# Delta rule pipeline: own slot orders at both ends, products a slot later, routed parts over two slots

**Profiler page.** One profiled execution on the slowest core, in us unless ns is written; L12 is line 12 of the kernel. 1 busy time (PEld: TensorE's weight loads), 2 busy tenths in 40 slices (PEclk: granted clock), 3 DMA queues, 4 the chain that ended last, 5 costly groups with the idle time before them and its releaser, 6 DMA issues.

```text
span 3410.0 us, 60847 instructions
## 1 busy us (share of the span) xinstructions
PE 2961.2 (87%) x19872; PEld 2453.6 (72%) x19888; DVE 2508.1 (74%) x6373; ACT 2089.2 (61%) x4556; POOL 1798.8 (53%) x1913
## 2 busy tenths in 40 slices
PE   4999999745689999999999999999999999866763
PEld 3777777624468878888788887888888888655552
DVE  4566666574568878888788887887878878777766
ACT  2566556423457767777677776777777777544431
POOL 1111111133666767667676676766767667564332
PEclk9999999867889999999999999999999999977875
DMA  2000000013566565665656666566565665522211
GB/s 91 1 0 0 0 0 0 3 45 94 142 190 196 165 196 149 191 191 167 195 145 195 192 164 193 151 193 192 163 194 148 196 192 162 157 69 86 69 33 49
DMA packets 572120, 422.73 MB, mean 124 GB/s; under 512 B 228691, under 2 KB 475219, under 8 KB 571734
## 3 DMA queue, kind: packets, MB, share of 16 engines
q1 hardware_dynamic: 571862, 419.51, 42.3%
HBM read 276.39 MB, written 143.01 MB: 123 GB/s over the span
## 4 chain that ended last, share of the span: by engine, by line
PE 70%; DVE 12%; POOL 10%; ACT 4%; issue 3%; DMA 1%; SPq 0%; DVEq 0%; POOLq 0%; ACTq 0%
PE bank L1847 21%; PE bank L1898 14%; PE bank L1992 6%; PE bank L1697 5%; PE bank L1878 4%; PE bank L1903 4%; POOL oT L766 4%; PE bank L1672 3%; PE bank L1609 3%; PE bank L1682 3%; DVE acc L1433 2%; POOL acc L733 2%; PE bank L1886 1%; POOL inv L750 1%; PE bank L1982 1%
## 5 line engine op out<-in xcount | busy, mean ns | idle before, releaser
L733 POOL TENSOR_TENSOR acc<-acc,shifted 128x510 f32<-128x510 f32 x384 | 563.7, 1473 | 555.9 <-DVE acc L1433 554.9
L1433 DVE SCALAR_TENSOR_TENSOR acc<-bank,conv_w,acc 128x254 f32<-128x254 f32 (+1 forms) x1536 | 627.3, 470 | 73.0 <-ACT acc L960 68.2
L958 ACT ACTIVATE shifted<-bank,conv_w 128x255 f32<-128x255 f32 x768 | 367.1, 478 | 242.5 <-issue 214.6
L1847 PE MATMUL bank<-x_k,w_kq 128*128 128x256 f32 x2048 | 495.1, 386 | 6.6 <-DMA x_k<-xT_scratch 5.5
L960 ACT ACTIVATE acc<-bank,conv_b,conv_w 128x256 f32<-128x256 f32 x768 | 440.2, 573 | 0.0
L1847 PEld LDWEIGHTS bank<-x_k,w_kq 128*128 128x128 f32 x2048 | 372.6, 191 | 72.8 <-issue 27.4
L750 POOL TENSOR_TENSOR inv<-inv,outer 128x30 f32<-128x30 f32 (+14 forms) x480 | 302.6, 630 | 37.6
L1878 PE MATMUL bank<-kq 128*128 128x256 f32 x1024 | 274.0, 417 | 30.0 <-ACT kq L970 27.7
L1992 PE MATMUL bank<-w_o,oT 128*128 128x256 f32 x1024 | 258.9, 398 | 45.9 <-POOL oT L766 45.9
L1992 PEld LDWEIGHTS bank<-w_o,oT 128*128 128x128 f32 x1024 | 198.5, 199 | 91.5 <-issue 49.8
L650 POOL TENSOR_TENSOR frs<-fvar,half_neg 128x2 f32<-128x2 f32 (+1 forms) x27 | 20.6, 764 | 448.5 <-DVE fvar L1153 448.5
(11 more groups left out here) (235 smaller groups left out, 6496.7 us busy)
## 6 DMA issues: line engine op xcount, KB each, us to landing
abc<-decay_scratch SPq DMA_DIRECT2D x64, 512.0 KB, 5.9
L_scratch<-LM SPq DMA_DIRECT2D x64, 512.0 KB, 3.3
M_scratch<-LM SPq DMA_DIRECT2D x64, 512.0 KB, 6.4
q_scratch<-kq SPq DMA_DIRECT2D x64, 512.0 KB, 6.7
LTm<-L_scratch SPq DMA_DIRECT2D x64, 512.0 KB, 4.5
MTm<-M_scratch SPq DMA_DIRECT2D x128, 256.0 KB, 4.3
kqm<-q_scratch SPq DMA_DIRECT2D x64, 512.0 KB, 4.1
k_scratch<-knw SPq DMA_DIRECT2D x64, 258.0 KB, 4.8
```

Source lines behind the costliest of these rows:

```text
L733: pool.tensor_tensor(dst, dst, shifted[:, u % 2, :, 1:], ALU.add).then_inc(Z["sumk" if u < 4 else "sumv"], 1)
L958: act.activation(shifted[:, u % 2, i % 2, 1:], pj[:, 0:SEQ - 1], ACT.Copy, scale=conv_w[:, kind, bass.ds(head, 1), TAPS - 2:TAPS - 1].rear ...
L1433: dve.scalar_tensor_tensor(out=acc[:, kind, i, t:], in0=pj[:, 0:SEQ - t], scalar=wcol, in1=acc[:, kind, i, t:], op0=ALU.mult, op1=ALU.add) ...
L1847: mm = pe.matmul(dst[:, i * SEQ:(i + 1) * SEQ], w[:, k, head * DK:(head + 1) * DK], x[:, k, :], start=(k == 0), stop=(k == CT - 1))
```

**Starting point.**

| | before |
|---|---|
| median of 3 runs | 3418.53 us (3415.76 to 3811.71) |
| profiled execution, its time | 3411.89 us |
| profiled execution, its span | 3410.0 us |
| mean granted TensorE clock | 0.935 |
| TensorE busy | 2961.2 us, 87% |
| VectorE busy | 2508.1 us, 74% |
| ScalarE busy | 2089.2 us, 61% |
| GpSimd busy | 1798.8 us, 53% |

**Reference program.**

```python
q = _silu(_dwconv_causal(x @ Wq, conv_q_w, conv_q_b))   # same for k, v; KS = 4 taps
alpha = jax.nn.sigmoid(x @ Wa + ba); beta = jax.nn.sigmoid(x @ Wb + bb)
def step(S, inp):                     # k scaled by DK ** -0.5
    qt, kt, vt, at, bt = inp
    err = jnp.einsum('bhvk,bhk->bhv', S, kt) - vt
    S = at[..., None, None] * S - bt[..., None, None] * err[..., None] * kt[:, :, None, :]
    return S, jnp.einsum('bhvk,bhk->bhv', S, qt)
o = (o - mu) * jax.lax.rsqrt(var + 1e-05) * ln_w + ln_b
o = (o * jax.nn.sigmoid(x @ Wg).reshape(B, T, H, DV)).reshape(B, T, H * DV)
return o @ Wo
# feed-forward: normalise each token, score 64 tiles by signs, choose one,
# min and max per tile over all tokens, spline on 4 channels, add to x
```

**Modification.** In slots 0 to 7 each engine gets its own order, in which keys and products of step s - 1 are done in slot s, into banks 3 to 7, which are free there; slot 8 begins with those of step 7. From slot 64 on each engine gets another order, and a routed unit is examined in parts 0 to 2 in its own slot and in parts 3 to 5 in the next. The 12 parts of the block inversion get uneven shares. The middle slots keep their order. Bank waits are taken from a record of each bank's last tenant. In the diff below the engines come in the order SyncE, GpSimd, ScalarE, VectorE, TensorE.

```diff
-LEAD = 12
-ROUND = 8
+FILL = LAG_V
...
+def kq_bank(x, u):
+    return 4 + u if x < FILL else ring_bank("kq", u)
+
+
+def kT_bank(x):
+    return 3 if x < FILL else ring_bank("kT", 0)
 
...
 PIECES = 4 * BATCH - 4
+SHARE = (3, 3, 1, 1, 3, 3, 1, 1, 3, 3, 0, 0)
...
 def eliminations():
     cost = [(t, 0.5 + 0.0048 * t * (BLK - 1 - t)) for t in range(BLK - 2, 0, -1)]
     total, done, parts = sum(c for _, c in cost), 0.0, [[] for _ in range(PIECES)]
+    ends = [sum(SHARE[:i + 1]) / sum(SHARE) for i in range(PIECES)]
     for t, c in cost:
-        parts[min(int((done + c / 2) / total * PIECES), PIECES - 1)].append(t)
+        parts[next(i for i in range(PIECES) if done + c / 2 < ends[i] * total)].append(t)
         done += c
...
+                if s == FILL:
+                    store_n(s - 1), load_decays(s), store_l(s - 1), store_m(s - 1)
+                if s < FILL:
+                    if s > 0:
+                        store_n(s - 1)
+                    if s >= 0:
+                        load_decays(s)
                     load_xk()
-                if hn is not None:
-                    load_l()
-                if ph == 0:
-                    blocks()
-                if nn is not None:
-                    load_m1()
-                if fn is not None:
-                    load_xv()
-                if hn is not None:
-                    load_m0(), load_q()
...
+                else:
+                    if nn is not None:
+                        load_b1()
+                    if hn is not None:
+                        load_l()
+                    if ph == 0:
+                        blocks()
+                    if hn is not None:
+                        load_b0(), load_xg(), load_bn()
+                    if nn is not None:
+                        load_m1()
+                    if fn is not None:
+                        load_xv()
+                    if hn is not None:
+                        load_q()
+                    if ph == BATCH - 1:
+                        inverses()
+                    if hn is not None:
+                        load_n(), load_m0()
...
+                def first_scales():
...
-                if p is not None:
-                    add_shifted(0), add_shifted(1)
-                eliminate(0)
-                if p is not None:
-                    add_shifted(2), add_shifted(3)
-                eliminate(1)
-                if rt:
-                    add_normed(tiles1, *rt)
-                if n is not None:
-                    powers()
-                if f is not None:
-                    add_shifted(4), add_shifted(5)
-                if n is not None:
-                    gated(0), gated(1)
-                eliminate(2)
-                eliminate(3)
-                if pn is not None:
-                    injected(pn)
-                if rt:
-                    routed_part(tiles1, *rt)
+
+                if s == FILL:
+                    injected(s)
+                if s < FILL:
+                    add_shifted(0), add_shifted(1), injected(s), eliminate(0), add_shifted(2), add_shifted(3), eliminate(1)
+                    eliminate(2), eliminate(3)
+                elif s < STEPS:
...
+                else:
+                    eliminate(0)
+                    if f is not None:
+                        add_shifted(4)
+                    if rt:
+                        first_scales()
+                    if f is not None:
+                        add_shifted(5)
+                    eliminate(1)
+                    if n is not None:
+                        powers()
+                    if old:
+                        routed_part(tiles1, *old)
+                    if n is not None:
+                        gated(0), gated(1)
+                    eliminate(2), eliminate(3)
+                    if rt:
+                        add_normed(tiles1, *rt)
...
             scales(tiles1, g, w)
+            routed_part(tiles1, *drained(STEPS + LAG_N - 1))
             add_normed(tiles1, g, b, w)
             routed_part(tiles1, g, b, w)
...
+                def keys(x):
+                    act.wait_ge(Z["kTp"], past(x + 1))
+                    need(act, Z["st_n"], 16 * x)
+                    act.copy(knw[:, 0:HG * DK], bank[kT_bank(x)][:]).then_inc(Z["kn"], 1)
...
+                if s == FILL:
+                    keys(s - 1)
+                if s < FILL:
+                    tap(0), tap(1)
+                    if s > 0:
+                        keys(s - 1)
+                    tap(2), tap(3), silu(0), silu(1)
+                elif s < STEPS:
...
+                else:
+                    if n is not None:
+                        second_sweep(0)
+                    if f is not None:
+                        tap(4)
+                    if n is not None:
+                        second_sweep(1), second_sweep(2)
+                    if f is not None:
+                        tap(5)
+                    if h is not None:
+                        first_sweep(0)
+                    if n is not None:
+                        updates(1)
+                    if h is not None:
+                        first_sweep(1), first_sweep(2), gate(0), updates(0)
+                    if f is not None:
+                        silu(2)
+                    if h is not None:
+                        state()
+                    if n is not None:
+                        affine(0), affine(1)
+                    if h is not None:
+                        first_out()
+                    if f is not None:
+                        values(0), values(1)
+                    if h is not None:
+                        from_state(), gate(1)
+                    if rt:
+                        signs(tiles1, rt[0], rt[2])
...
-                c = Chain(dve, R["dv"], past(PER * g))
+                begin = (0, 2, 2, 3, 6, 9)[part]
+                c = Chain(dve, R["dv"], past(PER * g) if T is tiles0 else past(PER * SEQS) + linked[0] - begin)
+                c.n = begin
...
 
                 def routed(part):
-                    if not rt:
+                    unit = rt if part < 3 else old
+                    if not unit:
                         return
...
+                if s == FILL:
+                    decays(s - 1), products(s - 1, 0), products(s - 1, 1), products(s - 1, 2), products(s - 1, 3)
+                if s < FILL:
+                    if s > 0:
+                        decays(s - 1)
+                    conv(0), conv(1)
+                    if s > 0:
+                        products(s - 1, 0), products(s - 1, 1), products(s - 1, 2), products(s - 1, 3)
+                    conv(2), conv(3)
+                elif s < STEPS:
...
+                else:
+                    if n is not None:
+                        second_sweep(0)
+                    routed(0)
+                    if n is not None:
+                        second_sweep(1)
+                    if h is not None:
+                        off_blocks(0)
+                    if f is not None:
+                        conv(4)
+                    if n is not None:
+                        second_sweep(2)
+                    if h is not None:
+                        first_sweep(0)
+                    routed(3)
+                    if f is not None:
+                        conv(5)
+                    if h is not None:
+                        first_sweep(1)
+                    if n is not None:
+                        second_out(), spread()
+                    if h is not None:
+                        first_sweep(2)
+                    if n is not None:
+                        moments_of_out()
+                    routed(4)
+                    if h is not None:
+                        weighted(), off_blocks(1)
+                    if n is not None:
+                        normalise()
+                    routed(1), routed(5)
+                    if h is not None:
+                        second_rhs()
+                    routed(2)
+                    if n is not None:
+                        residual()
...
-            for part in range(6):
-                examine(tiles1, g, b, w, part)
+            old = drained(STEPS + LAG_N - 1)
+            examine(tiles1, g, b, w, 0)
+            examine(tiles1, *old, 3), examine(tiles1, *old, 4), examine(tiles1, *old, 5)
+            examine(tiles1, g, b, w, 1), examine(tiles1, g, b, w, 2)
+            examine(tiles1, g, b, w, 3), examine(tiles1, g, b, w, 4), examine(tiles1, g, b, w, 5)
...
+                def ring(kind, u, x):
+
+                    b = kq_bank(x, u) if kind == "kq" else kT_bank(x) if kind == "kT" else ring_bank(kind, u)
+                    if b in tenant:
+                        emptied(*tenant[b])
+                    tenant[b] = (kind, u, x)
+                    return bank[b]
...
+                if s == FILL:
+                    keys(s - 1), products(s - 1, 0), products(s - 1, 1), products(s - 1, 2), products(s - 1, 3)
```

(198 more changed lines are left out.)

333 lines of the change are left out of this document (167 added, 166 removed).

**After the run.** Change in run time: -3.6%.

| | before | after |
|---|---|---|
| median | 3417.15 us (3415.03 to 3811.71, 4 runs) | 3292.36 us (3288.16 to 3299.41, 4 runs) |
| profiled span | 3410.0 us | 3288.9 us |
| mean granted TensorE clock | 0.935 | 0.951 |

The ratio is 0.9639, 95% interval [0.9616, 0.9661]; it leaves out the one slow run of before, of 3811.71 us. The time lies 2.6 us under the range of the prediction; the gain of 125 us is well above the 75 that were forecast.

A forecast was written before the change was run, and what follows sets the result against it. It took a serial chain to bound the first slots, waits between unfilled TensorE and VectorE the last ten, and nearly full TensorE the middle. 43 + 30 - 5 + 7 = 75 us gained, so 3343 us, range 3295 to 3388 us.

The forecast's parts named there:

- four terms: Whole kernel: 43 us at the first slots, 30 in the last ten, 5 lost behind them, 7 in between.
- the first slots: First eight slots: products a slot later break the serial chain, 143 us for 191.5, 43 us gained net.
- The last slots: Last ten slots: new orders and routed parts not waiting within one slot take back a third of TensorE's idle, 30 us.
- The middle slots: Slots between both ends: shares that put light pieces between the adds give perhaps 7 us.
- TensorE is nearly full: Slots between both ends: TensorE has little idle time left, so perhaps 7 us to gain.
- case for "slower": 42 middle slots: heavy pieces' extra 3.5 us reach TensorE, 147 us, time 3490 us; slower by over 2% given 0.04.
- The loop of about 16 us: First eight slots: taps, convolution tail, add, two silu passes and key copy remain, about 16 us a slot.
- 5 for slot 8: Slot 8: pays some 5 us for the products it inherits.
- slots 4 to 6: GpSimd holds the loop there with adds, injection and block inversion: 19, 22 and 22 us.
- Behind the last slot: After the last slot: VectorE's parts 3 to 5 of the unit before are added, about 5 us lost.

**Why the prediction was right on the side and too small.**

The change made the kernel 3.6% faster (ratio 0.9639, interval [0.9616, 0.9661]; 125 us). The main cause is the ten last slots, 64 to 73: 64.9 us of the 121 in the profiled spans, gained because a routed unit no longer holds up VectorE's queue. (A routed unit is the routing of some finished tokens. It goes from VectorE to ScalarE for the signs, back to VectorE, to GpSimd for the picks, and back to VectorE.) The second cause, 42.5 us, is the uneven shares of the block inversion in the middle slots.

The prediction had forecast 75 us, 3343 us, with a range of 3295 to 3388 us. The side and the places of the gain were right, but the time of 3292.36 us lies just outside its range: it sized two of its four terms at less than half. That it came as near as this is partly luck, as a third term, the first slots, was 19 us too large.

**The last slots: forecast 30 us, measured 65.** This is the step that failed most. The prediction saw TensorE idle for 28% of some 350 us (over the whole 383 us it was 31%) and took back a third, with no reading of what the idle time waited for. The waits say it: VectorE stood 41.5 us for ScalarE's signs and 9.6 us for GpSimd's picks, ahead of the copies that TensorE's sweeps needed, and TensorE waited 57.8 us for these copies, 19.0 us after the change. VectorE works its queue in order: in the kernel with whole units and the new orders, VectorE stood 7.6 us for the picks, and the copy that TensorE waited for came 4.2 us later, when the rest of the unit was done. The Trainium skill (PSUM — Partial Sum Buffer, Engine vs sequencer instructions) has the queues of ScalarE, VectorE and GpSimd as strict FIFO. That kernel's timeline agrees.

Four kernels with the uneven shares price the two edits. Old orders with whole units took 391.5 us in these slots; with the split alone 349.8 (383.2 where one part of the unit stood behind the residual); with the new orders alone 377.3; with both 318.1. The split brings 42 us without the new orders and 59 with them, the orders 14 without the split and 32 with it. The two together are worth more than their sum of 56 us: 73. The kernel before took 383.0 us and not 391.5: with whole units the heavy inversion parts delay the picks of three slots, which VectorE waited 10 us longer for, so by these two traces the uneven shares alone would have cost some 8 us here, a cost that the split avoids. With the split, the new orders and twelve even shares these slots took 323.1 us, so 59.9 of the 64.9 us need no uneven shares.

Part of the 65 us may have come with the clock, granted at 0.80 before and 0.90 after in this stretch, where TensorE's busy time fell by 21 us; that was not tried apart. What ends the gain is probably VectorE, which is 92% busy after (291.5 of 318 us); no run shows it. A better estimate was to be had from the trace of before: VectorE was busy 265.8 us in these slots, so a stretch that VectorE fills is the floor, and it was over 100 us under the 383 measured.

**The middle slots: forecast about 7 us, measured 42.** The step that failed is "TensorE is nearly full". That is an average: call a slot's number modulo 4 its phase, and slots of phases 0 to 2 took 34.6 to 34.9 us, slots of phase 3 took 37.9. In phase 3 GpSimd did the last two parts of the block inversion ahead of the power for the output's normalisation; VectorE's scaling waited for it (13.9 us in 1130) and TensorE's transposes for VectorE (19.0 us), up to 2.4 us at a time, eight times in 1130 us. With twelve even shares put back the kernel took 3333.47 us and phase 3 was back at 37.97 us. With ten even shares and two empty ones it took 3315.39 us, and phase 1 became the long one, 36.3 us. So two things are needed: the last two parts must be empty, which brings half of the 44 us, and the parts between the convolution's adds must not grow for it, which saves the other half. The heavy parts, which the prediction's case for "slower" feared at 147 us, cost nothing in the middle: all four phases are within 0.6 us of each other after. They stand behind everything that another engine waits for in their slot.

**The first slots: forecast 43 us, measured 24.** The mechanism, products done a slot later, was right: with the first eight slots in the old order the stretch was 271.1 us, as before, against 247.2 in the changed kernel and up to 254.0 in three others with the same code there. The loop of about 16 us is there too, 15.8, 15.6, 16.3, 17.9 and 16.4 us for slots 0 to 4, where they had been 21.8 to 24.1. Two sizes were off. The time of before was taken to the first projection for x_v, which stands in the middle of slot 8, so it was 191.5 us where eight slots took 967.7 - 786.6 = 181.1 us, 10.4 us too much. And slot 7 took 31.2 us up to slot 8's first projection, where the prediction had 16, with 5 for slot 8: in TensorE's queue slot 8's first projection stands behind slot 7's keys and products, so the chain is exposed once. TensorE stood 12.7 us for ScalarE's silu there:

```profile
939.07 1.12 PE L2033 MATMUL bank<-ident,kq 128*128 128x128 f32 x4 [8.70 <-ACT kq L1032]
944.16 5.79 PE L2018 MATMUL bank<-kq 128*128 128x256 f32 x16 [3.97 <-ACT kq L1032]
```

In slots 4 to 6 the prediction let GpSimd set the pace, at 19, 22 and 22 us, with 3.6 us for the injection. They took 16.4, 23.0 and 19.9 us, and the injection 1.9. GpSimd did hold up the others: with inversion parts 11.4 us long in slot 6, the next slot's adds started late, and ScalarE's third tap stood 7.75 us for them:

```profile
933.12 0.23 POOL L789 TENSOR_TENSOR inv<-inv,outer 128x30 f32<-128x30 f32 x1
933.31 2.47 POOL L772 TENSOR_TENSOR acc<-acc,shifted 128x510 f32<-128x510 f32 x2
```

```profile
934.68 0.47 ACT L1020 ACTIVATE shifted<-bank,conv_w 128x255 f32<-128x255 f32 x1 [7.75 <-POOL acc L772]
```

But this wait doesn't explain slot 7: with even shares it was 4.2 us, and slot 7 still took 30.6. The whole stretch was 244.2 us with even shares, 3.0 to 9.8 us shorter than in the four traces with the uneven ones, so the shares are at most about half of the 19 us that were missed.

**Behind the last slot: forecast 5 us lost, measured 3.** The sum is 82.9 us to 85.8. Kernels with whole units took 82.9 us there and four of the five with split units 85.7 to 86.6, but the fifth, with the old orders and one part of the unit behind the residual, 82.1; so that the parts of the unit before cost these 3 us is likely and not shown.

**What to carry to other kernels.**

Where a filler task is woven into a pipeline, look at the waits inside it before anything else: here an instruction that waited for another engine held back all that stood behind it in VectorE's queue, and cutting the task where it changes engines, with half of it an iteration later, took away much of what looked like general slack. Reorder with that, as the two were worth more together, and check that the moved part doesn't stand behind the last link of an iteration, as one misplaced part cost 33 us here. An average of 97% busy (TensorE, 1094.5 of 1130 us in the middle slots before) hid a phase that is longer than the others; measure the period of each phase, and place small filler ahead of what others wait for and large filler behind it.

**What the runs showed of the hardware.**

Some of VectorE's operations with two inputs in SBUF took longer where GpSimd worked beside them. In the last ten slots the same nine subtractions (smax, five of them 128x256, four 128x128) had a median of 415 ns before and 1358 ns after, up to 2575. Each of the nine began 0.1 to 0.3 us behind the start of a GpSimd operation and ended 0.1 to 0.3 us behind its end; it looks like waiting and not like slower work. The timeline of the changed kernel, VectorE and then GpSimd:

```profile
3054.03 0.68 DVE L1299 TENSOR_TENSOR smin<-far,tmin 128x256 f32<-128x256 f32 x1
3054.63 2.58 DVE L1300 TENSOR_TENSOR smax<-far,tmax 128x256 f32<-128x256 f32 x1
3057.24 0.42 DVE L1302 TENSOR_TENSOR run_min<-run_min,smin 128x256 f32<-128x256 f32 x1
```

```profile
3054.38 2.54 POOL L700 TENSOR_TENSOR stream<-stream,z 128x1024 f32<-128x1024 f32 x1
```

The mean of the 128x1024 product with `ors` rose from 1216 to 1868 ns. VectorE's busy time in these slots rose by 25.7 us (265.8 to 291.5) for nearly the same 800 instructions, so part of its 92% is probably waiting of this kind. The Trainium skill (SBUF — State Buffer, SBUF: two separate sides) has the shared port pair of VectorE and GpSimd as an exclusive lock held for a whole instruction, which a VectorE operation with two SBUF inputs takes against a GpSimd operation that reads SBUF. The timeline agrees: the subtraction, 0.42 us alone, took 2.58 us beside an add of 2.54 us that had begun first. What it would be worth to keep the two apart was not tried.
